# Starting 44 full expert blocks between the last three attention steps

### What does this kernel compute?

```python
x = L0_attn_query                                     # 8 x 1024 x 128
mod = (_silu(L0_c) @ L0_wmod).reshape(8, 6, 1, -1)
sa, ca, ga, sb, cb, gb = (mod[:, i] for i in range(6))
ga = (2 * (ga >= 0) - 1) * jnp.maximum(jnp.abs(ga), 0.25)
gb = (2 * (gb >= 0) - 1) * jnp.maximum(jnp.abs(gb), 0.25)
h = _layernorm(x, axis=-1) * (1 + ca) + sa
x = x + ga * attention(h)        # per step: y = r (S + u k v);  S = w S + k v
h = _layernorm(x, axis=-1) * (1 + cb) + sb
x = x + gb * experts(h)

def experts(h):                                       # 8192 tokens, E = 8, F = 512
    logits = h @ wr.T
    vals, idx = jax.lax.top_k(logits, 2)
    gating = softmax of the two
    cap = 2560                                        # T * 2 // E * 1.25
    mask = (idx[:, :, None] == jnp.arange(E)).any(axis=1)
    pos = jnp.cumsum(mask, axis=0) - 1                # place of the token with its expert
    keep = mask & (pos < cap)
    h1 = _gelu(rows_of_expert @ w1 + b1)
    y = h1 @ w2 + b2
    return the sum over the two experts of gating * y
```

### Which lines change?

The tile loop calls a new function at the end of each slot from step -1 on (the step of the last tile's levels; steps 0, 1 and 2 are those after it). In step -1 the tokens of the thirteen tiles already scattered are counted and a first table is made, of 44 blocks that these tiles fill whole. From slot 4 of step 0 to the end of step 2 each slot carries one of the 44 blocks on every engine, behind that slot's attention work. In step 2 all tokens are counted again, and a second table gives the remaining 27 blocks, which begin where each expert's early blocks ended (`begun`). The fix of the second gate moves to slot 6 of step 2, with scratch of its own. So that blocks and attention do not share PSUM banks, the transposed rows of two blocks share one bank and so do the results of two blocks; TensorE then waits for the copy, and for the weighing, of the block before instead of the block before that. The first rows are read when thirteen tiles are scattered, those of block 44 when all are.

```diff
+EARLY_BLOCKS, EARLY_TILES, FIRST_BLOCK_SLOT = 44, 13, 4
+
+
+def tile_steps(eng, tiles, early=None, front=None, mid=None, tail=None, rear=None, late=None, last_steps=None):
 
 
     stages = ((mid, 0), (front, 1), (tail, -1), (rear, -2), (late, -3), (early, 2))
@@ -47,6 +48,8 @@
                 tile = t + ahead
                 if stage and not (isinstance(t, int) and not 0 <= tile < tiles):
                     stage(slot, tile, (p + ahead) % 2, b + (p + ahead) // 2)
+            if isinstance(t, int) and t >= tiles - 1:
+                last_steps(slot, t - tiles)
 
     for t in range(-2, 4):
         step(t, t // 2, t % 2)
@@ -57,15 +60,19 @@
         step(t, t // 2, t % 2)
 
 
-def block_steps(eng, blocks, body):
-
-
-    for n in range(4):
-        body(n, n, 0)
-    with eng.Fori(1, blocks // 4) as g:
+def early_block(slot, step):
+
+    n = SLOTS_PER_STEP * step + slot - FIRST_BLOCK_SLOT
+    return n if 0 <= n < EARLY_BLOCKS else None
+
+
+def block_steps(eng, lo, hi, body):
+
+
+    with eng.Fori(lo // 4, hi // 4) as g:
         for i in range(4):
             body(4 * g + i, i, g)
-    for n in range(blocks // 4 * 4, blocks):
+    for n in range(hi // 4 * 4, hi):
         body(n, n % 4, n // 4)
 
 
...
+        up_bank = ((bank[1], bank[4]), (bank[0], bank[2]))
...
             for p in range(2):
-                sp.wait_ge(scat[p], 16 * SUB * TOPK * TILES // 2)
+                sp.wait_ge(scat[p], 16 * SUB * TOPK * ((EARLY_TILES + 1 - p) // 2))
             for n in range(2):
                 load_rows(row_of_block(n), n)
 
             def loads(n, i, g):
                 more_rows = not (isinstance(n, int) and n + 2 >= BLOCKS)
-                more_weights = not (isinstance(n, int) and n < 4)
                 row = row_of_block(n + 2) if more_rows else None
-                e = expert_of_block(n) if more_weights else None
+                e = expert_of_block(n)
                 if more_rows:
 
                     until(sp, S["gotT_ready"], n - 1)
                     until(sp, S["meta_ready"], n - 1)
                     load_rows(row, (i + 2) % 4)
-                if more_weights:
-
-                    sp.wait_ge(S["yo_step"], n - 3)
-                    load_weights(e, i)
-
-            block_steps(sp, BLOCKS, loads)
+
+                sp.wait_ge(S["yo_step"], n - 3)
+                load_weights(e, i)
+
+            for n in range(4):
+                row = row_of_block(n + 2)
+                until(sp, S["gotT_ready"], n - 1)
+                until(sp, S["meta_ready"], n - 1)
+                load_rows(row, (n + 2) % 4)
+            block_steps(sp, 4, EARLY_BLOCKS - 2, loads)
+            sp.wait_ge(S["table_ready"], 2)
+            for p in range(2):
+                sp.wait_ge(scat[p], 16 * SUB * TOPK * TILES // 2)
+            for n in range(EARLY_BLOCKS - 2, EARLY_BLOCKS):
+                loads(n, n % 4, n // 4)
+            block_steps(sp, EARLY_BLOCKS, BLOCKS, loads)
...
+            def last_steps(slot, step):
+                n = early_block(slot, step)
+                if n is not None and n >= 3:
+                    send_back(n - 3, (n - 3) % 4, (n - 3) // 4)
+
+            tile_steps(pool, TILES, early, None, mid, tail, rear, late, last_steps)
+            for n in range(EARLY_BLOCKS - 3, EARLY_BLOCKS):
+                send_back(n, n % 4, n // 4)
+            block_steps(pool, EARLY_BLOCKS, BLOCKS, send_back)
...
+            def last_steps(slot, step):
+                n = early_block(slot, step)
+                if n is not None and n >= 1:
+                    gelu(n - 1, (n - 1) % 4, (n - 1) // 4)
+
+            tile_steps(act, TILES, early, front, mid, tail, rear, None, last_steps)
+            gelu(EARLY_BLOCKS - 1, (EARLY_BLOCKS - 1) % 4, (EARLY_BLOCKS - 1) // 4)
+            block_steps(act, EARLY_BLOCKS, BLOCKS, gelu)
...
-                until(pe, S["gotT_sb"], n - 1)
+                until(pe, S["gotT_sb"], n)
                 for j in range(BJ):
-                    last = m.transpose(scores[i % 2][:, j * P:(j + 1) * P], got[:, i, j, 0:C], ident[:, :])
+                    last = m.transpose(scores[0][:, (i % 2) * BLK + j * P:(i % 2) * BLK + (j + 1) * P], got[:, i, j, 0:C], ident[:, :])
...
-                until(pe, S["yo_ready"], n - 1)
+                until(pe, S["yo_ready"], n)
                 for j in range(BJ):
                     for f in range(FB):
-                        last = m.matmul(bank[4 + i % 2][:, j * C:(j + 1) * C], hid[:, i % 2, f, j * P:(j + 1) * P],
+                        last = m.matmul(scores[1][:, (i % 2) * BLK + j * C:(i % 2) * BLK + (j + 1) * C], hid[:, i % 2, f, j * P:(j + 1) * P],
                                         wts[:, i, W2_AT + f * C:W2_AT + (f + 1) * C], start=(f == 0), stop=(f == FB - 1))
...
-            block_steps(pe, BLOCKS, experts)
+            def last_steps(slot, step):
+                if (step, slot) in ((-1, 12), (2, 3)):
+                    pe.wait_ge(S["table_step"], 1 if step == -1 else TABLE_STEPS + 1)
+                    if step == -1:
+                        pe.wait_ge(S["ruk_ready"], TILES)
+                    m.matmul((B3 if step == -1 else B7)[:, 0:E], ones[:, :], counts[:, :], start=True, stop=True).then_inc(S["counted"], 1)
+                n = early_block(slot, step)
+                if n == 0:
+                    for name in ("ruk_ready", "rate_ready", "kt_sb"):
+                        pe.wait_ge(S[name], TILES)
+                    pe.wait_ge(S["state_ready"], SUB * TILES)
+                    pe.wait_ge(S["a_copied"], LEVELS * TILES)
+                    pe.wait_ge(S["table_step"], 2)
+                if n is not None:
+                    experts(n, n % 4, n // 4)
+
+            tile_steps(pe, TILES, None, front, mid, tail, rear, None, last_steps)
+            block_steps(pe, EARLY_BLOCKS, BLOCKS, experts)
             for n in range(BLOCKS, BLOCKS + 2):
...
+            def count_rows():
+                v.tensor_copy(counts[:, :], so_far[:, :]).then_inc(S["table_step"], 1)
+
+            def block_table(part):
+
+
+
+                ts, at = S["table_step"], TABLE_STEPS * part
+                lo, hi = ((0, EARLY_BLOCKS), (EARLY_BLOCKS, NBT))[part]
+                num = hi - lo
+                dve.wait_ge(S["counted"], part + 1)
+                v.tensor_scalar(count_i[:, :], (B3, B7)[part][:, 0:E], float(CAP), float(part * (BLK - 1)), ALU.min, ALU.add).then_inc(ts, 1)
+                dve.wait_ge(ts, at + 2)
...
+                v.tensor_scalar(row_at[:, lo:hi], row_of[:, lo:hi], float(E * CAP), None, ALU.min).then_inc(S["table_ready"], 1)
+                if part == 0:
+                    v.tensor_tensor(begun[:, 0:E], cum[:, 0, E:2 * E], cum[:, 3, E:2 * E], ALU.subtract).then_inc(ts, 1)
+                    dve.wait_ge(ts, at + 14)
+                    v.tensor_scalar(begun[:, 0:E], begun[:, 0:E], float(EARLY_BLOCKS), 0.0, ALU.add, ALU.max).then_inc(ts, 1)
+                    dve.wait_ge(ts, at + 15)
+                    v.tensor_tensor(begun[:, 0:E], begun[:, 0:E], cum[:, 0, E:2 * E], ALU.min).then_inc(ts, 1)
+                    dve.wait_ge(ts, at + 16)
+                dve.wait_ge(S["table_ready"], part + 1)
...
-            block_steps(dve, BLOCKS, experts)
+            def last_steps(slot, step):
+                if (step, slot) in ((-1, 10), (2, 2)):
+                    count_rows()
+                if (step, slot) in ((-1, 13), (2, 4)):
+                    block_table(0 if step == -1 else 1)
+                n = early_block(slot, step)
+                if n is not None:
+                    experts(n, n % 4, n // 4)
+                if (step, slot) == (2, 6):
+                    fix_gate(GB_R, 3)
+
+            tile_steps(dve, TILES, early, front, mid, tail, rear, late, last_steps)
+            block_steps(dve, EARLY_BLOCKS, BLOCKS, experts)
             for n in range(BLOCKS - 2, BLOCKS):
```

More of the change, by code:

```diff
@@ L36 @@
 SLOTS_PER_STEP = 16
-def tile_steps(eng, tiles, early=None, front=None, mid=None, tail=None, rear=None, late=None):
+EARLY_BLOCKS, EARLY_TILES, FIRST_BLOCK_SLOT = 44, 13, 4
+def tile_steps(eng, tiles, early=None, front=None, mid=None, tail=None, rear=None, late=None, last_steps=None):
     stages = ((mid, 0), (front, 1), (tail, -1), (rear, -2), (late, -3), (early, 2))
@@ L98, in build @@
     BLOCKS = TOK * TOPK // BLK + E - 1
+    assert EARLY_BLOCKS <= (EARLY_TILES * TILE * TOPK - E * (BLK - 1)) // BLK
+    assert BLOCKS - EARLY_BLOCKS >= ((TILES - EARLY_TILES) * TILE * TOPK + 2 * E * (BLK - 1)) // BLK
     W2_AT, B1_AT, B2_AT = F, 2 * F, 2 * F + FB
@@ L243, in build @@
         row_at = sb("row_at", [P, NBT], I32)
+        count_f = sb("count_f", [P, E])
+        begun = sb("begun", [P, E + 1])
+        block_row = sb("block_row", [P, EARLY_BLOCKS])
         place = yo[:, 0, :, :].rearrange("p j c -> p (j c)").bitcast(I32)
@@ L250, in build @@
         silu_rep = wts[:, 0, 0:B * P].rearrange("p (b c) -> p b c", b=B)
```

(65 more changed lines are left out.)

### What did one profiled run look like?

How to read it: one execution, slowest core, us unless ns; L and a number is a source line. 1 busy time by engine, 2 the same in 40 slices (tenths; PEclk the granted TensorE clock), 3 DMA queues, 4 the chain that set the end, 5 groups by cost and what they waited for, 6 DMA issues and landing times.

```text
span 886.8 us, 18648 instructions
## 1 busy us (share of the span) xinstructions
PE 752.7 (85%) x4929; PEld 616.0 (69%) x4929; DVE 649.7 (73%) x2672; ACT 356.1 (40%) x841; POOL 520.0 (59%) x804
## 2 busy tenths in 40 slices
PE   3879899889889988988898773099999999999945
PEld 1546786677667766866776762089999999999911
DVE  1889899998998998989989852455555555555547
ACT  2423456345543643464455321044444444444400
POOL 5334557767767776777677745435555555556510
PEclk9999999999999999999999755599999999999969
DMA  4895000000000000000000001456666777777468
GB/s 142 317 415 229 1 7 19 16 20 17 25 13 22 16 22 13 25 17 16 18 19 23 21 18 37 140 167 227 227 226 230 228 232 230 227 231 231 138 216 352
DMA packets 42599, 106.25 MB, mean 120 GB/s; under 512 B 9399, under 2 KB 19475, under 8 KB 41520
## 3 DMA queue, kind: packets, MB, share of 16 engines
q1 hardware_dynamic: 31600, 84.42, 28.3%
q0 software_dynamic: 8640, 17.06, 5.6%
q10 hardware_dynamic: 2304, 4.20, 1.2%
HBM read 65.07 MB, written 41.49 MB: 120 GB/s over the span
## 4 chain that ended last, share of the span: by engine, by line
PE 28%; issue 26%; POOL 18%; DVE 13%; ACT 3%; DMA 2%; POOLq 1%; SPq 1%; DVEq 0%; ACTq 0%
POOL back L519 11%; PE scores L736 8%; DVE A L1017 3%; DVE R L1011 3%; PE bank L669 2%; POOL sent L507 2%; ACT xn L537 2%; DMA shifted<-back 2%; PE bank L718 2%; POOL rstd L455 2%; POOL spare L309 2%; PE bank L704 2%; PE bank L707 2%; PE bank L796 2%; PE bank L809 1%
## 5 line engine op out<-in xcount | busy, mean ns | idle before, releaser
L637 ACT ACTIVATE hid<-bank,wts 128x256 f32<-128x256 f32 x284 | 118.2, 470 | 167.4 <-PE bank L854 166.1
L519 POOL DMA_INDIRECT back<-yo,dest x142 | 139.3, 981 | 59.0 <-issue 58.8
L507 POOL DMA_INDIRECT sent<-pay,slot x128 | 135.1, 1056 | 37.7 <-issue 36.5
L864 PEld LDWEIGHTS bank<-wts,hid 128*128 128x128 f32 x1136 | 137.8, 192 | 3.6
L864 PE MATMUL bank<-wts,hid 128*128 128x128 f32 x1136 | 138.1, 275 | 0.0
L736 PE MATMUL scores<-R,K 128*128 128x128 f32 x896 | 129.8, 290 | 7.9 <-DVE R L1011 7.2
L854 PE MATMUL bank<-gotT,wts 128*128 128x256 f32 x568 | 135.7, 382 | 0.0
L736 PEld LDWEIGHTS scores<-R,K 128*128 128x128 f32 x896 | 116.2, 199 | 21.5 <-DVE R L1011 12.1
L854 PEld LDWEIGHTS bank<-gotT,wts 128*128 128x128 f32 x568 | 103.4, 192 | 11.4
L478 POOL TENSOR_TENSOR K<-K,total 128x256 f32<-128x256 f32 x96 | 74.0, 771 | 62.6 <-PE scores L736 61.9
L1011 DVE TENSOR_TENSOR R<-R,total 64x256 f32<-64x256 f32 x192 | 93.2, 485 | 13.1 <-PE scores L736 11.4
(11 more groups left out here) (248 smaller groups left out, 1488.7 us busy)
## 6 DMA issues: line engine op xcount, KB each, us to landing
wts<-in_ffn_w_dram SPq DMA_DIRECT2D x71, 578.0 KB, 3.7
sent<-hid SPq DMA_DIRECT2D x8, 1320.0 KB, 18.7
got<-sent SPq DMA_DIRECT2D x71, 132.0 KB, 2.4
back<-hid SPq DMA_DIRECT2D x8, 1024.0 KB, 19.5
x_all<-in_attn_query_dram SPq DMA_DIRECT2D x16, 256.0 KB, 2.6
out_dram<-x_all ACTq DMA_DIRECT2D x16, 256.0 KB, 6.5
back<-yo,dest POOLq DMA_INDIRECT x142, 2.5
sent<-pay,slot POOLq DMA_INDIRECT x128, 2.3
```

The source lines that it names most:

```text
L507: g.indirect_dma_start(out=sent[:, :], out_offset=bass.IndirectOffsetOnAxis(ap=slot[:, q, k:k + 1], axis=0), in_=pay[:, q, k // TOPK, :], ...
L519: g.indirect_dma_start(out=back[:, :], out_offset=bass.IndirectOffsetOnAxis(ap=dest[:, i, j:j + 1], axis=0), in_=rows_out[:, i, j, :], in_ ...
L637: a.activation(hid[:, i % 2, f, 0:BLK], bank[2 * (i % 2) + h][:, (f % 2) * BLK:(f % 2 + 1) * BLK], ACT.Gelu_apprx_tanh, bias=wts[:, i, B1_ ...
L864: last = m.matmul(bank[4 + i % 2][:, j * C:(j + 1) * C], hid[:, i % 2, f, j * P:(j + 1) * P], wts[:, i, W2_AT + f * C:W2_AT + (f + 1) * C] ...
```

### How long did it take before?

| | before |
|---|---|
| median of 3 runs | 888.12 us (886.98 to 888.89) |
| profiled execution, its own time | 888.59 us |
| its span | 886.8 us |
| TensorE busy | 752.7 us, 85% |
| VectorE busy | 649.7 us, 73% |
| GpSimd busy | 520.0 us, 59% |
| ScalarE busy | 356.1 us, 40% |

### What did the forecast say?

Where the change acts, a chain of single tiles that leaves TensorE idle was taken as the bound. 44 us earlier start less 9 us attention work and 7 us stalls gives 28 us: 888 - 28 = 860 us, range 849 to 875.

### Did it help?

The kernel now needs 3.9% less time.

| | before | after |
|---|---|---|
| median | 888.5 us (886.98 to 890.42, 4 runs) | 855.71 us (853.64 to 858.6, 4 runs) |
| ratio | | 0.9614, 95% interval 0.9588 to 0.9641 |
| profiled execution, its own time | 888.59 us | 853.64 us |
| its span | 886.8 us | 851.9 us |
| TensorE busy | 752.7 us, 85% | 747.8 us, 88% |

The account below looks back on a forecast made before the run.

Parts of the forecast that it names:

- The first block would start near 532 us: Start of the block phase: first table at 518 us, then loads; first block near 532 us, 44 us earlier.
- 15 us for weights and rows: Between first table and first block: loading charged at the 15 us it took before, with 173 GB/s moved in that stretch.
- TensorE would stand idle for that time: Ahead of the first block: TensorE waits in program order for weights and rows, and the attention behind it waits too.
- Attention work on TensorE inside the block phase would cost 9 us: Among the early blocks: xn2, logits, h2 and output products, transposes and counts take about 9 us at full speed.
- Stalls of the second table, the gate fix and late rows would cost 7 us: Block phase: VectorE lacks room for second table (5.4 us) and gate fix (3.8 us); with late rows, 7 us of stalls.
- GpSimd's 24 sends were the strongest way to a slower kernel: Sends between blocks: lateness holds up output buffers; early blocks at 4.6 us cost 37 us, time 897 us; chance of slower 0.06.
- The blocks themselves and the return of the rows would stay as they are: After the early blocks: no block removed, 3.75 us each; the 27 remaining blocks and the return of the rows unchanged.
- the main mechanism: From tile 15's key transposes to the experts: 44 blocks start inside the chain that leaves TensorE idle, 44 us earlier.
- the 28 us forecast: Whole kernel: gain of 28 us, from 44 us earlier start less 9 us attention work and 7 us stalls.

### Why was the prediction right on the time, and where its steps missed?

The main cause of the measured outcome: expert blocks fill the idle time of TensorE in the last three attention steps. Before, TensorE was busy for 4.69 us of the stretch from 540 to 560 us, at half clock; with the change it is busy for all 20 us, at full clock. The first expert rows come at 528.3 us instead of 576.1, and of these 47.8 us the block phase gives 14.4 back. The time fell from 888.5 to 855.7 us (ratio 0.9614, 0.9588 to 0.9641); 860 us were forecast, with a range of 849 to 875.

That gain has two parts. With the 44 blocks moved behind the attention, but both tables and all early loads kept, the kernel took 879.1 us, against 891.0 us for the kernel before on that chip: 11.9 us of gain (ratio 0.9867, 0.9817 to 0.9917) come from a table, weights and rows that are ready when the attention ends, and the other 21 to 23 us from computing in the gaps. The number of blocks is no excess either: with 24 early blocks TensorE waited 16.5 us at the end of the attention for rows behind the last tile's eight sends, and the kernel took 869.8 us, 21.1 us less than the kernel before.

The Trainium skill, page Perfetto Trace Analysis, section Optimization Strategy, says of kernels with several regimes that "performance may be improved by interleaving those regimes in addition to optimizing within each regime". This case's trace agrees: one regime was bound by a chain from engine to engine, the other by TensorE, and TensorE's 4.69 busy us of 20 became 20.00.

Point by point:

- **The first block would start near 532 us, since a first table at 518 us is followed by 15 us for weights and rows.** (The two make 533 us.) It started at 528.3 us, 4 us sooner: the table was made by 516.3 us, and the way from it to the first rows took 12.0 us. The 15 us came from a stretch with another wait in it. Before, SyncE had issued the weights by 566.3 us and then waited 6.9 us for the scatter of the last tile: its last send's instruction ended at 568.36 us and the rows were asked for at 574.0. That scatter was late beside the weights: its last four sends, issued while the weights moved, took 5.7 to 6.9 us to land, its first four 2.3 to 2.6 us. With the change the scatter of the thirteen tiles had ended at 510.0 us, the rows followed right behind the weights, and at a DMA share of 0.91 from 518 to 528 us it was indeed weights and rows that took the 12.0 us.
- **TensorE would stand idle for that time, and the attention with it.** It hardly did: its idle ahead of the first rows is 1.0 us. It was still busy with tile 15's products, which ran at half clock until 527.3 us and had themselves waited 3.5 us behind the first table on VectorE. Most of the load time was covered by work.
- **Attention work on TensorE inside the block phase would cost 9 us.** It cost 5.1 us. No row stood behind the 9 us. The same instructions are listed with 13.0 us in the trace before, at half clock, where four transpositions take 1.12 us; among full blocks the same four take 0.60 us, 0.44 from start to start.
- **Stalls of the second table, the gate fix and late rows would cost 7 us.** That the sum, 7.1 us, was met is in part luck: the second table stalled TensorE 2.1 us and cost 1.7 us more in a product at half clock, the gate fix 2.0 us, late rows nothing. In their place stood 1.25 us that the sum did not name, at the last block, whose second product waits for the weighing of the block before it in the same bank. That the first two come from VectorE is shown: with the table cut into four parts and the fix put where VectorE idled, both idles are gone and the kernel took 851.7 us. The Trainium skill, page Perfetto Trace Analysis, section Optimizing Scalar/DVE Operations, says of Scalar and Vector that where they "aren't saturated, but are causing bubbles on other engines, breaking up instructions may allow work to be completed sooner". Here a run of instructions was spread over four blocks, not one instruction split; for that the trace agrees, with VectorE at 14.9 us of the 20 us that held a 2.1 us bubble, and no bubble there after the split.
- **GpSimd's 24 sends were the strongest way to a slower kernel.** GpSimd did fall behind (21 of the 24 sends lay among the blocks), but TensorE never waited for it. After a group of sends it works without waiting for VectorE for several blocks and then waits again (0.79 us at 630.3 us), so its lateness was made up before it held up another engine.
- **The blocks themselves and the return of the rows would stay as they are.** Second products start 3.73 us apart before and after. The return got 1.4 us shorter and the first two blocks 1.2 us longer, which nearly cancels.

So the main mechanism was the one forecast, but two terms of the sum were too pessimistic: the start by 4 us and the attention work by 4 us. In the two profiles the gain is 34.9 us against the 28 us forecast, as small terms that the sum did not hold take back about 1 us. The medians lie only 32.8 us apart (the profiled execution of the change is its fastest, 853.64 us), which brings the time 4 us below the forecast. Left open: about 0.5 us of the block phase have no row of their own, and that the weights delayed the scatter before was not tried by itself.

### What carries over to other kernels?

Where two stages of a kernel are joined by a chain that leaves the busiest engine idle, look first for what of the later stage needs only part of the earlier one; here 13 of 16 tiles filled 44 of 71 blocks. Put such work between the steps of the chain in the program order of every engine, enough of it to cover also the hand-over at the end (counts, table, scatter, loads), and cut side work of a second engine into pieces that fit its spare time in one block. Before charging a wait to the transfer that lands last, read what the issue of that transfer itself had waited for, and what else the DMA engines carried meanwhile.

### What did the runs show of the hardware that was not expected?

- ScalarE's switch between the gelu and the exponential costs two table loads of 1.28 us each around each of the two exponentials that now lie among the blocks; TensorE did not wait for it at either place.
- GpSimd's indirect sends of 128 rows follow each other at about 1.28 us (0.97 us busy and 0.30 us of issue), and SyncE's issue of the rows that wait for them came 5.6 us (before) and 2.2 us (with 24 early blocks) after the last send's instruction had ended. The DMA engines differed: before, four loads of weights (578 KB each) were moving, at a DMA share of 0.84 from 562 to 572 us, and the last four sends took 5.7 to 6.9 us to land instead of 2.3 to 2.6; with 24 early blocks the share between the last send and the issue was 0.18.
- A TensorE idle of 2.1 us was followed by a product at half clock (3.55 us instead of 1.89); after an idle of 2.0 us it ran at full speed (1.89 us by the timeline). In this kernel an idle of about 2 us may or may not cost that.
